# Four graph layers on eight cores: stationary tiles placed 32 bytes past the moving ones mod 256, before 64

**Profiler page.** The page is one execution under the profiler, slowest core; times in us unless marked ns, Lnnn a source line. Parts: engine busy times, 40 slices in busy tenths (PEclk is TensorE's granted clock), DMA queues, the critical chain, the costliest instruction groups (busy, mean ns, idle before and its releaser), DMA issues.

```text
span 135.5 us, 3062 instructions; the slowest of 8 cores (134.4 to 135.5 us)
## 1 busy us (share of the span) xinstructions
PE 129.2 (95%) x1072; PEld 127.4 (94%) x1072; DVE 99.9 (74%) x337; ACT 92.0 (68%) x242; POOL 51.1 (38%) x69
## 2 busy tenths in 40 slices
PE   6989999999999999999999999999999999999950
PEld 6979999999999999999999999999999999999950
DVE  0379999598997779677999798075895989613682
ACT  3676989877797776989976674444699696645100
POOL 1000014977430495659395314941220263710000
PEclk9999999999999999999999999999999999999996
DMA  3999900000000800000000000000000000000022
GB/s 94 200 276 251 347 18 5 0 5 0 0 1 5 77 0 0 5 2 0 2 5 0 2 0 0 0 5 0 0 2 5 0 0 0 5 0 0 5 77 77
DMA packets 3423, 4.99 MB, mean 37 GB/s; under 512 B 592, under 2 KB 1744, under 8 KB 3408
## 3 DMA queue, kind: packets, MB, share of 16 engines
q1 hardware_dynamic: 3408, 4.79, 13.8%
HBM read 4.26 MB, written 0.53 MB: 35 GB/s over the span
## 4 chain that ended last, share of the span: by engine, by line
PE 87%; DVE 5%; DMA 4%; ACT 1%; issue 1%; SPq 1%; DVEq 0%; ACTq 0%
PE bank L563 10%; PE bank L570 10%; PE bank L564 10%; PE bank L547 7%; PE bank L542 7%; PE bank L543 7%; PE bank L537 6%; PE bank L626 5%; PE bank L742 5%; DMA x_in<-x 4%; PE bank L662 3%; PE bank L663 3%; DVE x_nat L1039 2%; PE bank L730 2%; PE bank L732 1%; PE bank L731 1%
## 5 line engine op out<-in xcount | busy, mean ns | idle before, releaser
L1125 POOL TENSOR_TENSOR t_lo<-hT,t_hi 128x256 fp32r<-128x256 f32 x16 | 11.7, 738 | 34.8 <-ACT t_hi L794 34.8
L1129 POOL TENSOR_TENSOR rstd<-rstd,neg_half 128x2 f32<-128x2 f32 x12 | 8.5, 707 | 21.7 <-DVE rstd L1033 21.6
L563 PE MATMUL bank<-adjT_hi,n_hi 128*128 128x256 f32 x64 | 16.4, 282 | 0.0
L564 PE MATMUL bank<-adjT_lo,n_hi 128*128 128x256 f32 x64 | 16.2, 280 | 0.0
L960 DVE TENSOR_TENSOR n_lo<-bank,n_hi 128x256 fp32r<-128x256 f32 x24 | 9.9, 419 | 6.9 <-ACT n_hi L794 6.7
L794 ACT ACTIVATE n_hi<-bank 128x256 fp32r<-128x256 f32 x24 | 9.2, 382 | 5.1 <-PE bank L663 2.8
L570 PE MATMUL bank<-adjT_hi,n_lo 128*128 128x256 f32 x64 | 12.1, 281 | 0.0
L563 PEld LDWEIGHTS bank<-adjT_hi,n_hi 128*128 128x128 f32 x64 | 12.1, 189 | 0.0
L564 PEld LDWEIGHTS bank<-adjT_lo,n_hi 128*128 128x128 f32 x64 | 12.1, 189 | 0.0
L542 PE MATMUL bank<-m_hi,w_hi 128*128 128x256 f32 x40 | 12.0, 303 | 0.0
L960 DVE TENSOR_TENSOR q_lo<-bank,q_hi 128x256 fp32r<-128x256 f32 x24 | 10.1, 421 | 1.9 <-ACT q_hi L794 1.3
(11 more groups left out here) (168 smaller groups left out, 479.4 us busy)
## 6 DMA issues: line engine op xcount, KB each, us to landing
At_f<-adjT SPq DMA_DIRECT2D x4, 256.0 KB, 6.4
A_f<-adj SPq DMA_DIRECT2D x1, 1024.0 KB, 9.8
late_raw<-late_w SPq DMA_DIRECT2D x1, 576.0 KB, 10.7
x_in<-x SPq DMA_DIRECT2D x2, 256.0 KB, 4.6
out<-x_nat SPq DMA_DIRECT2D x4, 128.0 KB, 1.7
w_raw<-w_w SPq DMA_DIRECT2D x1, 256.0 KB, 7.8
dinv_row<-dinv_scratch SPq DMA_DIRECT2D x1, 256.0 KB, 5.6
u_raw<-u_w SPq DMA_DIRECT2D x1, 128.0 KB, 7.2
```

The source lines that it names most:

```text
L563: pe.matmul(b1, n_hi[k][:, c, :], mat_hi[:, c, own], start=start and c == 0, stop=False)
L564: pe.matmul(b1, n_hi[k][:, c, :], mat_lo[:, c, own], start=False, stop=False)
L1125: pool.tensor_tensor(t_lo[k][:, own], hT[u][:], t_hi[k][:, own].bitcast(F32), ALU.subtract)\
```

**Old kernel.**

| what | value |
|---|---|
| time, median of 3 runs (range) | 137.87 us (137.75 to 138.85) |
| the profiled execution: its time, its span | 137.27 us, 135.5 us |
| TensorE matmuls (PE) busy | 129.2 us, 95%, x1072 |
| TensorE weight loads (PEld) busy | 127.4 us, 94%, x1072 |
| VectorE (DVE), ScalarE (ACT), GpSimd (POOL) busy | 99.9, 92.0, 51.1 us |
| share of PE in the chain that ended last | 87% |
| mean granted TensorE clock of the eight cores | 0.991 to 1.000 |

**Computes.**

```python
def reference(x, adj, ...):
    x = _layernorm(x + _L0_gnn_ref(x, adj, adj, ..., 5))   # gated recurrent layer, 5 steps
    x = _layernorm(x + _L1_gnn_ref(x, adj, adj, ...))      # Chebyshev hops of adj, relu
    x = _layernorm(x + _L2_gnn_ref(x, adj, ...))           # tanh-capped attention masked by adj
    x = _layernorm(x + _L3_gnn_ref(x, adj, ...))           # Chebyshev hops of the scaled Laplacian
    return x

# one of the five steps of the first layer
m_in = jnp.einsum('nm,bmd->bnd', in_matrix, h)
m_out = jnp.einsum('nm,bmd->bnd', out_matrix, h)
av = jnp.concatenate([m_in, m_out], axis=-1)
u3 = h @ u3_w.T + u3_b
z = jax.nn.sigmoid(av @ w3_w.T + w3_b + u3)
r = jax.nn.sigmoid(av @ w4_w.T + w4_b + u3)
hv = jnp.tanh(av @ w5_w.T + w5_b + (r * h @ u5_w.T + u5_b))
h = (1.0 - z) * h + z * hv
```

**Modification.** The tile neg_half (4 floats in each partition) is allocated after dinv_row in place of ahead of w_hi. The tiles between the two places (w_hi, w_lo, n_hi, n_lo, x_in, x_nat, gates, v_buf, kept, e_buf, t_f, m_f, bias_row, dinv_row) begin earlier by the room that it took; those ahead (adjT, adj, lapT, t, m, q, ident) and those behind (hT, xv and smaller ones) begin where they did.

```diff
         bias = sb("bias", [P, 4])
         ident, ones = sb("ident", [P, P]), sb("ones", [P, P])
-        neg_half = sb("neg_half", [P, C])
         w_hi, w_lo = sb("w_hi", [P, QK + 1, P], F32R), sb("w_lo", [P, QK + 1, P], F32R)
         n_hi_both, n_lo_both = sb("n_hi", [P, LANES, C, P], F32R), sb("n_lo", [P, LANES, C, P], F32R)
         n_hi, n_lo = ([both[:, k, :, :] for k in range(LANES)] for both in (n_hi_both, n_lo_both))
@@ -424,6 +423,7 @@
         t_f, m_f = per_unit("t_f", [P, HN]), per_unit("m_f", [P, HN])
         bias_row = sb("bias_row", [P, LANES, P])
         dinv_row = sb("dinv_row", [P, P, C])
+        neg_half = sb("neg_half", [P, C])
         eps, root_of_one = sb("eps", [P, 1]), sb("root_of_one", [P, 1])
         hT = per_unit("hT", [P, HN])
```

**Estimate beforehand.** The prediction took TensorE to bound the kernel, its time being matmul spacing times number. At unchanged spacing the change summed to 0, giving 137.9 us, range 135.0 to 140.3.

**After the run.** Run time went up by 0.76%.

The changed kernel takes 138.6 us (median, 138.25 to 141.61) against 137.44 us of the kernel before in the same rounds (137.05 to 138.85). The ratio is 1.0076, 95% interval 1.0059 to 1.0093: slower by three quarters of a per cent. 137.44 is the median of 22 runs of the kernel before; the 137.87 given earlier was that of the first three of them. One run of the changed kernel (141.61 us), two of the kernel before beside the later experiments and one of the run at distance 128 (all 154 us) had the cores of one die at a lower granted clock, and all ratios and intervals leave them out.

A forecast was written before the change was run, and what follows sets the result against it.

The forecast's parts named there:

- What bounds the kernel: 20 to 70 us: TensorE busy throughout at full clock, 428 matmuls in 50.0 us; time is matmul spacing times number.
- the spacing at distance 32 taken as unchanged: Matmuls loading weights or node tiles: distance goes from +64 to +32, spacing stays, sum 0, 137.9 us.
- The chance on a time within 1%: Whole kernel: chance of 0.47 that the time stays within 1%, with no change, 137.9 us, as likeliest case.
- The way to slower: Weight and node tile loads: 32 bytes acts like distance 0, 696 x 2.5 ns = 1.7 us more, 139.6 us; slower 0.30.
- The way to faster: Same pairs: quiet spacing everywhere at the new distance, 696 x 4.2 ns = 2.9 us less, 135.0 us; faster 0.23.
- Side tiles: Gates, v, kept: move 32 bytes without being loaded, keep accesses of 0.4 us on other engines, which have slack.

**Why the prediction was right in its range and wrong about the spacing.**

**The measured cause.** The change makes 658 spacings of TensorE longer, from 115.6 to 118.4 ns in the mean, 1.66 us in all, and 0.36 us come back in other spacings; the cores' spans grow by 1.30 us and the time by 0.76%. It is the distance that does it: the start of the next stationary tile minus the start of the moving one, mod 256 bytes, 64 before and 32 after. With all tiles shifted by 32 bytes and the distance of 64 kept, the time was that of before (ratio 1.0008, 115.8 ns); with all shifted and the distance of 32, the loss was there (1.0063, 118.4 ns); with w and n (weights and node tiles, the stationary operands) alone shifted, it was there too (1.0102, 118.4 ns). The matmuls of the attention scores, whose two tiles kept their distance in every run, stayed at 118.7 to 119.4 ns.

**What bounds the kernel: right.** The prediction took the time for the spacing of the matmuls times their number, with TensorE busy throughout at full clock. That held in every run. The other engines did the same work in the same busy time, and all spacings summed to 128.7 us before, 128.8 with everything shifted and the distance kept, 129.8 to 130.2 at distances of 32, 96 and 128, and 130.6 at 0.

**The step that failed: the spacing at distance 32 taken as unchanged.** The prediction read three distances off the trace (117.5 or 113.3 ns at +64, 120 at 0, 118 at -64), called distance worth 0 to 2.5 ns, and set the sum at 0 for the new one. The new distance costs 2.8 ns per spacing. Behind it stands a misreading. The prediction saw both 113.3 and 117.5 ns for the same pair, put the shorter one down to a quiet stretch near the end (from 119 us, when the other engines have less to do), and concluded that the pair need not be the cause. But in the kernel before 27 to 62% of the main loop's spacings are short too, by core, and after the change the quiet stretch itself has 118.3 ns. The two values are two repeating sequences that the matmuls fall into at this distance, of 113.4 and 117.8 ns in the mean. The short one held 49% of the spacings before and 0.1% after. Its loss is 2.5 of the 2.8 ns; the rest is that the new sequence, of 118.4 ns, is longer than the old long one.

**The chance on a time within 1%: it came in, by luck.** The prediction gave 0.47 to a time within 1% because it expected no change of spacing, and 137.9 us as the value. The time did stay within 1% (ratio 1.0076), but the spacing changed and the loss is clear of its interval (1.0059 to 1.0093). It is under 1% only because the short sequence had held no more than half of the spacings: had it held all, some 611 spacings times 5.0 ns would be 3.1 us, over 2% (an estimate from the two traces).

**The way to slower: right that the two tiles' distance can cost, near in size by luck, wrong in its reason.** The prediction priced it at 696 matmuls times 2.5 ns, 1.7 us, and 139.6 us. The trace shows 1.66 us over 658 spacings, 2.8 ns each where no other event falls into them; the count was of matmuls with such operands, where the load that overlaps a stream is that of the next matmul. But the 2.5 ns was the step from the long spacing of 117.5 ns to the 120 ns of distance 0, and what was lost is the short sequence; that the two sizes agree is chance. The time came to 138.6 us and not 139.6 because the kernel before took 137.44 us in the same rounds, not 137.87, and because other spacings gave back 0.36 us; the remaining 0.2 us is within the spread of the runs. The reason given was that 32 is near 0. With a distance of 96 bytes the kernel took 138.54 us at 118.2 ns, as bad as 32, and with 128 it took 139.0 us; nearness is not the rule.

**The way to faster: did not come.** It would have had the short spacing everywhere. Of the distances tried for w and n none had it everywhere: 49% of the spacings at 64, 3% at 128, under 1% at the others.

**Side tiles: right in outcome.** The other tiles that the change moves (gates, v, kept) were said not to be loaded by TensorE and to cost nothing, as the other engines have slack. With all but w and n in their old places the loss was no smaller (ratio 1.0102). But gates is loaded, as the stationary tile of 28 matmul records with xv moving; these follow each other at 111.5 ns before and 111.6 ns after the change.

**Whether the two reads are independent.** With the same instructions the mean spacing is 115.6 ns at a distance of 64 bytes and 119.7 ns at 0. The Trainium skill's page "SBUF — State Buffer", section "Who interferes with whom", gives TensorE two independent read ports, one for the moving operand and one for the weight load, and says that PE never waits on anyone. By that rule the time would not have moved; the measurement decides. Columns alone do not set the spacing either: in the kernel before, matmuls of 128 fp32r columns (v_hi moving, a tile of t loaded next) follow each other at 112 ns, those of 256 columns at 113 to 120. The Trainium skill's page "TensorE: Matmul & The Clock Gate", section "Back-to-back issue gap", has the spacing set by both the load and the matmul, and the trace agrees.

**What stays open.** That the two reads get in each other's way is the plain reading, since with both shifted together nothing changed, but this was tried with one shift only (32 bytes), and no run shows where they meet. Why 64, and no other distance tried for w and n, lets the short sequence form, and what picks the short or the long one after an interruption, is not settled. Distances of 160, 192 and 224 were not tried for w and n. In the last stage, where n moves (its 256 columns in two blocks) and lapT is loaded, the same kernels have them: 119.8 ns at 160, 117.8 at 192 (the kernel before) and 116.9 at 224 (the changed one), 15% of it at 114 ns or less. So what 64 does for w and n is not the only way to short spacings. Nor is the period of 256 bytes tested: all these tiles have sizes that are multiples of 512 bytes, so within a kernel the distance is one and the same mod 512 too. Only 0 can be compared: w and n at 256 mod 512 have 119.7 ns, and the scores at 0 mod 512 have 118.7 to 119.4.

**What to carry to other kernels.**

When TensorE is full and each matmul loads a fresh stationary tile, look at single spacings and not at mean busy time; here two repeating values for the same pair showed that something besides the work set them. The place of a small tile in the allocation order was then worth 0.8 to 1.6% without any instruction changed. So note the distance of moving and stationary tiles and measure several values, as neither "further apart" nor "a multiple of 64" predicted the outcome here. Shifting all tiles together is the control that separates distance from alignment.

**What the runs showed of the hardware.**

The spacing of matmuls of 256 fp32r columns with a fresh 128x128 load each depends on the distance of the two tiles. One profiled execution each, on eight cores, all at full granted clock between 20 and 70 us; the spacings are those under 130 ns:

| stationary minus moving start, bytes mod 256 | mean spacing, ns | 114 ns or less | ratio to before |
|---|---|---|---|
| 0 (256 mod 512) | 119.7 | 0.4% | 1.0157 (1.0135 to 1.0180) |
| 32 (the change) | 118.4 | 0.1% | 1.0076 (1.0059 to 1.0093) |
| 64, all tiles 32 bytes higher | 115.8 | 45% | 1.0008 (0.9985 to 1.0032) |
| 64 (before) | 115.6 | 49% | 1 |
| 96 | 118.2 | 0.0% | 1.0090 (1.0060 to 1.0121) |
| 128 | 118.6 | 3% | 1.0121 (1.0089 to 1.0152) |

By their intervals 0 is slower than 32 and 96; 32, 96 and 128 are not all told apart. The sequences repeat to the nanosecond or two for long runs: 113 113 114 or 117 118 118 at 64, 120 almost throughout at 0, a mix of 115 to 122 at 128. Starts of the moving and stationary tiles that are no multiple of 64 bytes cost nothing by themselves (ratio 1.0008, 0.9985 to 1.0032, with all of them off it).
